# Swapping the rope's two 64-partition halves by DMAs within SBUF, issued from ScalarE, in a one-core transformer-layer kernel

### What is the reference?

```python
def _rotate_half(x):
    x1, x2 = jnp.split(x, 2, axis=-1)
    return jnp.concatenate([-x2, x1], axis=-1)

def _apply_rope(x, cos, sin):
    return x * cos[None, None] + _rotate_half(x) * sin[None, None]
...
# h: 1024 rows of 512; 32 query heads and 8 key/value heads of 128
q = _dequant_matmul(h, qw_q, scales_q); k = ...; v = ...
q = _apply_rope(q, cos, sin)
k = _apply_rope(k, cos, sin)
scores = einsum(q, k) / sqrt(128), causal; attn = softmax(scores); ctx = attn @ v
x = x + ga * _dequant_matmul(ctx, qw_o, scales_o)
h = _layernorm(x) * (1 + cb) + sb
x = x + gb * (h @ W_base.T + b_base + the two best of 8 LoRA experts)
```

### What was edited?

The two ScalarE copies become two DMAs from SBUF to SBUF, both issued on ScalarE's queue; each adds 16 to a semaphore of its buffer. GpSimd's product with the cosine waits for VectorE's product instead of the swap; only the sum waits for the swap. The scheduler's table gives ScalarE 0.15 instead of 1.3 for a swap, and what follows a swap becomes ready 2.5 later (`LANDING`); the orders of all engines are made anew from that.

```diff
-        work.add("act", 1.3, "swap", j, c, [("rotate", j, c, 0)] + [("rot_sum", j - 1, c, 0)] * (j >= 1))
+        work.add("act", 0.15, "swap", j, c, [("rotate", j, c, 0)] + [("rot_sum", j - 1, c, 0)] * (j >= 1))
...
-SIGNAL, LOAD = 0.2, 5.0
+SIGNAL, LOAD, LANDING = 0.2, 5.0, 2.5
...
-        way[x] = work[x][1] + SIGNAL + max((way[y] for y in followers[x]), default=0)
+        way[x] = work[x][1] + SIGNAL + LANDING * (x[1] == "swap") + max((way[y] for y in followers[x]), default=0)
...
-                admit(y, max(work[y][3], max(ended[z] for z in after[y]) + SIGNAL + loaded))
+                admit(y, max(work[y][3], max(ended[z] + LANDING * (z[1] == "swap") for z in after[y]) + SIGNAL + loaded))
...
-        rot_swapped, rot_cos = sem("rot_swapped"), sem("rot_cos")
+        rot_swapped, rot_cos = [sem("rot_swapped0"), sem("rot_swapped1")], sem("rot_cos")
...
+        def swapped(n, j):
+
+            return (REP + 1) * n + j + 1
...
             def rope_sum(n, j, c):
...
-                pool.wait_ge(rot_swapped, rope(n, i))
+                pool.wait_ge(rot_mul, rope(n, i))
                 pool.tensor_tensor(a, a, cos_s[:, cols], ALU.mult).then_inc(rot_cos, 1)
                 pool.wait_ge(rot_cos, rope(n, i))
+                pool.wait_ge(rot_swapped[c], 32 * swapped(n, j))
                 pool.tensor_tensor(a, a, rot_b[i % 2], ALU.add).then_inc(rot_sum, 1)
...
                 act.wait_ge(rot_mul, rope(n, i))
                 if i >= 2:
                     act.wait_ge(rot_sum, rope(n, i) - 2)
-                act.activation(rot_b[i % 2][0:half_], rot_p[i % 2][half_:HD], ACT.Copy)
-                copy(rot_b[i % 2][half_:HD], rot_p[i % 2][0:half_], rot_swapped)
+                act.dma_start(rot_b[i % 2][0:half_], rot_p[i % 2][half_:HD]).then_inc(rot_swapped[i % 2], 16)
+                act.dma_start(rot_b[i % 2][half_:HD], rot_p[i % 2][0:half_]).then_inc(rot_swapped[i % 2], 16)
...
             def rotate(n, j, c):
...
                 if i >= 2:
-                    dve.wait_ge(rot_swapped, rope(n, i) - 2)
+                    dve.wait_ge(rot_swapped[c], 32 * swapped(n, j - 1))
```

### What did one profiled run look like?

The page is one execution under the profiler, slowest core; times in us unless marked ns, Lnnn a source line. Parts: engine busy times, 40 slices in busy tenths (PEclk is TensorE's granted clock), DMA queues, the critical chain, the costliest instruction groups (busy, mean ns, idle before and its releaser), DMA issues.

```text
span 1087.1 us, 15260 instructions
## 1 busy us (share of the span) xinstructions
PE 1023.1 (94%) x5292; PEld 817.0 (75%) x5292; DVE 844.1 (78%) x1252; ACT 657.9 (61%) x1300; POOL 650.1 (60%) x635
## 2 busy tenths in 40 slices
PE   2677999999999999999999999999999999999797
PEld 1445887788778877788788877887778878887565
DVE  7797769977798779886897779877988689776435
ACT  3635656665576657676666557665767566666420
POOL 2478446844496438754595449643875459467840
PEclk9987999999999999999999999999999999999999
DMA  5501200021001200021002100120002100211002
GB/s 198 222 1 59 79 1 1 2 78 59 1 1 57 66 16 1 6 89 43 1 1 78 59 1 1 56 67 15 2 3 91 44 1 35 83 49 49 21 1 77
DMA packets 21436, 46.59 MB, mean 43 GB/s; under 512 B 3560, under 2 KB 3824, under 8 KB 20848
## 3 DMA queue, kind: packets, MB, share of 16 engines
q1 hardware_dynamic: 21360, 45.63, 12.9%
HBM read 43.52 MB, written 2.10 MB: 42 GB/s over the span
## 4 chain that ended last, share of the span: by engine, by line
PE 79%; DVE 9%; issue 4%; POOL 3%; ACT 3%; DMA 1%; SPq 0%; DVEq 0%; POOLq 0%; ACTq 0%
PE bank L1242 12%; PE bank L1202 12%; PE bank L1203 11%; PE bank L1204 11%; PE bank L1283 10%; PE bank L1274 7%; PE bank L1270 7%; PE bank L1271 6%; DVE proj_f L1029 2%; DVE w_f L1029 2%; PE bank L1273 2%; DVE prob L1042 2%; DVE prob L991 1%; ACT prob L871 1%; DVE neg_max L1070 1%
## 5 line engine op out<-in xcount | busy, mean ns | idle before, releaser
L754 POOL TENSOR_SCALAR prob<-prob,inv_sum 128x1024 f32<-128x1024 f32 (+7 forms) x256 | 191.7, 757 | 247.9 <-DVE inv_sum L1053 245.7
L796 ACT ACTIVATE pt_hi<-bank 128x512 fp32r<-128x512 f32 x288 | 170.5, 598 | 145.6 <-PE bank L1283 111.7
L1075 DVE TENSOR_TENSOR pt_lo<-bank,pt_hi 128x512 fp32r<-128x512 f32 x288 | 197.1, 686 | 57.8 <-ACT pt_hi L796 54.3
L871 ACT ACTIVATE prob<-bank,neg_max 128x1024 f32<-128x1024 f32 (+7 forms) x256 | 188.1, 739 | 46.7 <-DVE neg_max L1070 45.3
L1070 DVE TENSOR_REDUCE neg_max<-bank 128x1 f32<-128x1024 f32 (+5 forms) x192 | 183.0, 953 | 36.4 <-PE bank L1274 34.5
L1283 PE MATMUL bank<-ident,prob 128*128 128x128 f32 x1152 | 173.8, 274 | 2.1 <-POOL prob L754 1.3
L1283 PEld LDWEIGHTS bank<-ident,prob 128*128 128x128 f32 x1152 | 142.0, 141 | 31.7 <-POOL prob L754 2.5
L1274 PE MATMUL bank<-k_hi,q_lo 128*128 128x512 f32 (+5 forms) x384 | 152.4, 397 | 0.0
L1242 PE MATMUL bank<-h_hi,w_hi 128*128 128x512 f32 x384 | 132.2, 427 | 16.7 <-DVE proj_f L1029 8.8
L1270 PE MATMUL bank<-k_hi,q_hi 128*128 128x512 f32 (+5 forms) x384 | 139.6, 364 | 5.4 <-ACT prob L871 4.1
L723 POOL TENSOR_TENSOR proj_f<-proj_f,cos_s 128x512 f32<-128x512 f32 x64 | 86.8, 1356 | 95.2 <-ACT rot_b L796 95.2
(11 more groups left out here) (140 smaller groups left out, 1913.6 us busy)
## 6 DMA issues: line engine op xcount, KB each, us to landing
w_int<-in_qkv_w SPq DMA_DIRECT2D x32, 384.0 KB, 3.0
w_int<-in_o_w SPq DMA_DIRECT2D x32, 256.0 KB, 2.6
w_f<-in_o_s SPq DMA_DIRECT2D x32, 256.0 KB, 4.0
prob<-in_hid SPq DMA_DIRECT2D x4, 512.0 KB, 10.4
acc<-in_mod_t SPq DMA_DIRECT2D x2, 1024.0 KB, 8.2
acc<-in_wmod SPq DMA_DIRECT2D x1, 2048.0 KB, 10.7
prob<-in_mod_t SPq DMA_DIRECT2D x2, 1024.0 KB, 8.0
out_x<-acc SPq DMA_DIRECT2D x8, 256.0 KB, 2.1
```

Of the source, the lines that this page charges most:

```text
L754: ins = pool.tensor_scalar(probs(t, g), probs(t, g), inv_sum[:, u:u + 1], 1.0, ALU.mult, ALU.mult)
L871: ins = act.activation(probs(t, h + i), ps, ACT.Exp, bias=neg_max[:, u:u + 1], scale=1.0, accum_out=row_sum[:, u:u + 1])
L1075: dve.tensor_tensor(pt_lo[:, u, :], pt_ps[u][:, :], f32(pt_hi[:, u, :]), ALU.subtract).then_inc(pt_lo_done, 1)
```

### How fast was the old version?

| | |
|---|---|
| median of three runs | 1087.6 us (1086.72 to 1088.02) |
| profiled execution | 1088.88 us, span 1087.1 us, mean granted TensorE clock 0.985 |
| TensorE matmul busy | 1023.1 us, 94% of the span |
| VectorE busy | 844.1 us, 78% |
| ScalarE busy | 657.9 us, 61% |
| GpSimd busy | 650.1 us, 60% |
| the chain that ended last | TensorE 79%, VectorE 9%, issue 4%, GpSimd 3%, ScalarE 3% |

### What did the forecast say?

The prediction took TensorE to bound the kernel from 200 us on. From 1087.6 us it took 1 us for TensorE's idle time in seven groups and 1 us for the first group, giving 1085.6 us, range 1079 to 1094.

### Did it help?

The kernel now needs 0.62% more time.

The changed kernel takes 1093.8 us (median of four runs, 1092.4 to 1095.3) against 1087.2 us before: a ratio of 1.0062 with a 95% interval of 1.0044 to 1.0079. It is slower by 6.7 us. Its profiled execution took 1093.49 us, with a span of 1091.7 us; the span before was 1087.1 us.

The account below looks back on a forecast made before the run.

Parts of the forecast that it names:

- TensorE bounds the kernel and ScalarE has time to spare: Between 200 and 337 us, one group's worth, TensorE is busy 136.2 of 137.0 us, ScalarE only 88.0.
- what can be won or lost is TensorE's idle time: TensorE idles 0.8 us in a middle group, perhaps 5 us over seven groups; 1 us of that was taken as gain.
- The remade orders: Orders of all engines, made anew, can move the end by some us either way; no term in the sum.
- The swap and the cosine product took 2.55 us: In the rope's chain, copies and then cosine product, 2.55 us, become product beside transfer, 2.6 us; latency stays about the same.
- 101 us of ScalarE's time is removed, and 160 issues are added: On ScalarE, 80 swaps of two copies, 0.632 us each, go; 160 DMA issues in its queue and a landing come.
- A freer ScalarE delivers first parts sooner: In the first group, 60 to 200 us, ScalarE delivers exponentials and first parts sooner; 1 us was taken as gain.
- The first group gives 1 us, the others 1 us: 1 us from TensorE's waits in the first group, 60 to 200 us, and 1 us from its idle time in seven groups.
- The clock could cost or give up to 4 us: Granted clock is 0.76 from 100 to 120 us, after the waits; a shift there can cost or give back 4 us.
- The strongest way to the other side: Transfers land in 4 us or more, rope sums come late; TensorE waits half a us more per group, 2 in the first.

### Why was the prediction wrong?

The forecast was 1085.6 us, a little faster; the kernel became slower by 6.7 us (1093.8 against 1087.2, ratio 1.0062, interval 1.0044 to 1.0079), inside the stated range and on the other side. The step that failed is the one that went from "TensorE bounds the kernel and ScalarE has time to spare" to "what can be won or lost is TensorE's idle time": it left out VectorE, which became busy 8.8 us longer without one instruction more. The remade orders, named beside the sum with no term, cost 6.5 us when timed alone.

**The main cause.** VectorE multiplies the projection by the sine with two inputs in SBUF (the sine product), and GpSimd's two-input rope operations (cosine product, sum, low part, 1.3 us each) hold such a product up: 0.68 us alone, up to 1.8 us behind one of them. The change shifts the two engines' operations against each other so that the product is held up longer, in the one part of each group where VectorE has little room: where the next group's projections and ropes are made beside the attention, it has 45.8 us of work in a stretch of 51.8. There the eight sine products take 11.7 us instead of 9.7, VectorE is busy 47.7 us, its combines (the adding up of a projection's scaled products, which free TensorE's banks) come late, and the stretch takes 53.2 us instead of 51.8: 8.0 us over six groups. TensorE's waits for combines go from 12.7 to 18.6 us. With the sine left out and a one-element maximum in place of the product, which reads one SBUF tile and which GpSimd doesn't hold up, the kernels before and after take 1080.3 and 1080.2 us; with that maximum lengthened to nearly the load that VectorE had before (86.0 us against 88.3), the changed kernel takes 1086.7 us, ratio 0.9999 to the kernel before, in place of 1093.8.

The Trainium skill, in "SBUF — State Buffer", section "Who interferes with whom", has it that a VectorE instruction with two SBUF inputs contends with a GpSimd instruction that reads SBUF; by the section "SBUF: two separate sides" of the same page, whichever of the two starts first gets the shared pair of ports for the whole instruction, and the other is blocked. The trace agrees: a product that began at 541.85 us ended at 543.63, 0.55 us after GpSimd's operation had ended at 543.08, all 54 that were held up in the changed kernel ended 0.55 us after the GpSimd operation under which they began, and with one input all 80 took 0.67 to 0.69 us.

**Which half of the change costs what.** The orders made from the new table, with the old copies and no transfer, cost 6.5 us (1093.5 us, ratio 1.0058), and they show the cause above without any transfer: the sine products take 94.2 us instead of 88.3, and TensorE waits 17.4 us for combines instead of 12.7. The transfers with the orders of before cost 3.6 us (1090.6 us, ratio 1.0035), in another way: the waits for combines stay at 12.9 us, and those for the first parts, which ScalarE makes in the queue that now issues the DMAs, go from 0.2 to 2.5 us. Together the two cost 6.7 us and not 10. ScalarE's new order alone, all else as before, costs 5.4 us (1092.5 us, ratio 1.0049), and in a third way: the sine products take less time than before, 84.1 us, the waits for combines are 13.3 us, and TensorE waits longer for exponentials and for low parts of probabilities (12.5 us instead of 9.1).

The changed kernel shows the first way and hardly the other two: of the 6.5 us by which TensorE's idle time grew, 5.9 us are waits for combines, while those for exponentials and low parts of probabilities are 9.5 us (9.1 before) and those for first parts under 1 us.

ScalarE's new order puts swaps, first parts and high parts of probabilities ahead of the rope's high parts: these start 0.94 us after the sum's end in the changed kernel, 0.27 us before. GpSimd's low parts don't move by that: they start 2.5 us after the sum's end in the changed kernel and 2.6 us before. What grew are the hold-ups behind sums (12.1 to 18.4 us) and cosine products (1.8 to 7.0 us), not those behind low parts (21.9 and 20.3 us).

The steps of the prediction:

- *TensorE bounds the kernel, so ScalarE's time is nearly free, and TensorE's idle time is what can be won.* Right as to ScalarE: 103 us of its busy time went and nothing was won. The second half is the step that failed: from TensorE's 0.8 us of idle time in a group I read how little could be won, and not that VectorE stood just behind it. A window of a whole group (111.8 of 137 us busy) hid the stretch of 52 us in which VectorE is busy 88% of the time.
- *The swap and the cosine product took 2.55 us, and the transfer beside the cosine product takes 2.6, so the latency stays as it was.* Mis-sized. One transfer lands 2.3 us after its issue, but the second is issued behind the first: from the first issue to the last landing the mean is 3.0 us, against 1.27 for the copies. From the sine product's end to the sum's end it is 6.56 us instead of 5.52, although the cosine product runs beside the transfer. That overlap is worth much: with the cosine product held back until the landing the kernel took 1105.4 us.
- *101 us of ScalarE's time is removed, and 160 issues are added.* The price of the issues was left out. A pair holds ScalarE's queue for 0.47 and 0.62 us, 89 us in all, of which 30 lie under activations that still run. "A freer ScalarE delivers first parts sooner" had some 44 us to draw on and not 101, and the transfers with the orders of before made first parts come later.
- *The first group gives 1 us, the others 1 us.* The change was 0.9 us ahead at 172 us and 1.8 us ahead at 291 us, and then each of the six full stretches took back 0.6 to 1.8 us. So the opening gained, but not by shorter waits as forecast: from 60 to 200 us TensorE's waits for combines and exponentials are 14.1 us, against 12.6 before. What made the gain wasn't separated.
- *The remade orders move the end by some us either way.* I wrote this down beside the sum and gave it no term. It was the largest single effect: 6.5 us with the copies kept.
- *The clock could cost or give up to 4 us.* It played no part in the loss: in the six stretches of 52 us where the time is lost the granted clock was 1.00 before and after, and the low stretch in the opening only moved (0.74 from 60 to 80 us and 0.91 from 100 to 120 us, against 0.83 and 0.76).
- *The strongest way to the other side, 1093 us, by transfers that land in 4 us or more and late rope sums.* It had a part of the way: sums do come 1 us later, and TensorE's idle time in such a stretch goes from 0.3 to 1.0 us. But the landing takes 2.3 us (3.0 for the pair), and the first group didn't lose the 2 us given to it, so that the size comes out right is luck. That GpSimd's operations hold up VectorE's own instructions wasn't in it, and without the hold-ups nothing is lost.

The first theory after the result, that the early cosine product by itself runs into the next sine product, was wrong too: with the copies and orders of before it left the time as it was (1086.7 us, ratio 0.9997).

**What stays open.** The hold-ups were shown to be needed for the loss, not to measure it. With ScalarE's new order alone the sine products took 84.1 us, less than the 88.3 of before, and the kernel was still 5.4 us slower, so longer hold-ups are not the only way by which such an order costs time. It wasn't run with the one-input operation. The lengthened one-input operation gives VectorE 2.3 us less than the kernel before has in the sine products and 11.8 us less than the changed kernel, it also takes the hold-ups off GpSimd (its rope operations take 313 us in sum instead of 332), and its counterpart in the kernel before wasn't run; so VectorE's share in the loss isn't parted from GpSimd's. Why the transfers' own cost nearly vanishes under the remade orders wasn't separated, nor which engine's shift brings sums and cosine products over the sine products.

### What carries over to other kernels?

Before calling an engine free or a gain bounded, cut the profile into the stretches of the pipeline: the second-busiest engine may have 12% of room in one of them where the average shows more, and instructions of it that read two SBUF tiles get longer when GpSimd's operations move, with nothing of its own changed. When a change also edits the costs of a scheduler, forecast the orders as a change of their own, and time them alone. A DMA issued from a compute engine's queue costs that queue its issue, which busy time doesn't show: two issues of 0.47 and 0.62 us stood for copies of 0.63 us each, though a third of the issue time lay under activations that still ran.

### What did the runs show of the hardware?

- The issue of a DMA from SBUF to SBUF, 64 partitions of 2 KB, holds ScalarE's queue for 0.47 us, and for 0.62 us where it follows right behind another (medians of 80 each), up to 1.3 us.
- Such a transfer of 128 KB lands 2.3 us after its issue (2.2 to 4.2). The Trainium skill, in "DMA: Bandwidth & Descriptors", section "Anatomy of one DMA — SWDGE (gpsimd) path", gives about 2.0 us fixed plus the bytes at 436 GB/s for DMAs that GpSimd issues, which makes an estimate of 2.3 us for 128 KB. The trace has the same 2.3 us for one issued by ScalarE; at this one size it doesn't part the fixed time from that of the bytes.
- A one-element maximum by VectorE, 128 x 512 in float32 from SBUF to SBUF, took 0.67 to 0.69 us in each of its 80 uses, in each of three kernels, beside the same GpSimd operations that stretch a product of two SBUF tiles to 1.8 us. GpSimd's own operations get shorter beside it: the 80 low parts of the rope take 105 us in sum, against 117 us beside the products.
- A VectorE product of two SBUF tiles (128 x 512, float32, 0.68 us alone) that began while GpSimd ran an operation with two SBUF inputs, and was held up by over 0.1 us, ended 0.55 us after that operation, 50 times of 50 in the kernel before and 54 of 54 in the changed one.
